# Attention scores of four heads at once, in four row tiles and four PSUM banks, with the context in a lent score bank

**Profiler page.** How to read it: one execution, slowest core, us unless ns; L and a number is a source line. 1 busy time by engine, 2 the same in 40 slices (tenths; PEclk the granted TensorE clock), 3 DMA queues, 4 the chain that set the end, 5 groups by cost and what they waited for, 6 DMA issues and landing times. The chain is left out here.

```text
span 3004.6 us, 50513 instructions
## 1 busy us (share of the span) xinstructions
PE 2781.7 (93%) x17072; PEld 2102.8 (70%) x17088; DVE 1739.5 (58%) x3468; ACT 977.1 (33%) x1968; POOL 1028.6 (34%) x741
## 2 busy tenths in 40 slices
PE   6967999999999999969999999999689999999997
PEld 2425676767777776747787887888567777777775
DVE  8955666656566666656544444443566655665653
ACT  1215666656565666631111111111112111112111
POOL 1004676666666676553101101110332222222210
PEclk9987999999999999989999999999899999999998
DMA  4234453535344453433100000000443333333321
GB/s 163 106 104 154 135 173 123 175 110 172 129 159 154 130 174 121 149 117 99 43 29 15 15 29 29 29 3 12 126 153 95 116 113 108 102 118 105 95 63 35
DMA packets 212679, 306.49 MB, mean 102 GB/s; under 512 B 14266, under 2 KB 93178, under 8 KB 209722
## 3 DMA queue, kind: packets, MB, share of 16 engines
q1 hardware_dynamic: 210682, 299.88, 30.8%
q0 software_dynamic: 1728, 3.16, 0.4%
HBM read 268.94 MB, written 34.05 MB: 101 GB/s over the span
## 5 line engine op out<-in xcount | busy, mean ns | idle before, releaser
L785 POOL TENSOR_TENSOR at_bias<-at_bias,at_mask 128x1024 f32<-128x1024 f32 x224 | 480.1, 2146 | 318.4 <-DMA at_bias<-in_fside_Bx16xSxS 317.3
L1146 DVE CUSTOM_DVE_ANT_0 at_bias<-at_bias,at_bank_score 128x512 f32<-128x512 f32 x512 | 337.6, 685 | 370.2 <-PE at_bank_score L1020 313.5
L882 ACT ACTIVATE at_y<-at_bias,at_nmax 128x512 f32<-128x512 f32 x512 | 364.9, 715 | 54.0 <-PE at_bank_probT L1027 27.0
L1532 POOL TENSOR_SCALAR expert_WH<-expert_stage 128x1024 fp32r<-128x1024 f32 x128 | 165.5, 1293 | 511.0 <-PE expert_bank_out L98 313.0
L1027 PEld LDWEIGHTS at_bank_probT<-at_ident,at_y 128*128 128x128 f32 x2048 | 237.3, 142 | 126.5 <-issue 94.0
L1027 PE MATMUL at_bank_probT<-at_ident,at_y 128*128 128x128 f32 x2048 | 324.5, 282 | 0.0
L1866 DVE CAST ff_gH<-ff_g 128x512 fp32r<-128x512 f32 x128 | 69.4, 542 | 391.9 <-ACT ff_g L1605 391.7
L1605 ACT ACTIVATE expert_g<-expert_bank_hid,expert_b1c 128x512 f32<-128x512 f32 x128 | 88.3, 690 | 622.4 <-PE expert_bank_hid L98 622.4
L1605 ACT ACTIVATE ff_g<-ff_bank_hid,ff_b1c 128x512 f32<-128x512 f32 x128 | 88.3, 689 | 613.7 <-PE ff_bank_hid L98 613.7
L890 ACT ACTIVATE at_probT<-at_bank_probT 128x512 f32<-128x512 f32 x256 | 153.5, 600 | 313.2 <-PE at_bank_probT L1027 313.2
L96 PE MATMUL expert_bank_out<-expert_WH,expert_gH 128*128 128x512 f32 x512 | 204.7, 400 | 19.7 <-DVE expert_gL L1868 19.6
(11 more groups left out here) (319 smaller groups left out, 5876.0 us busy)
## 6 DMA issues: line engine op xcount, KB each, us to landing
at_bias<-in_fside_Bx16xSxS SPq DMA_DIRECT2D x256, 512.0 KB, 3.4
expert_stage<-in_L_cond_Wi SPq DMA_DIRECT2D x128, 256.0 KB, 2.7
expert_stage<-in_L_cond_Wo SPq DMA_DIRECT2D x128, 256.0 KB, 2.9
st_f<-in_x SPq DMA_DIRECT2D x8, 1024.0 KB, 7.0
x_after_layer<-st_y SPq DMA_DIRECT2D x8, 1024.0 KB, 4.8
at_x<-x_after_layer SPq DMA_DIRECT2D x32, 256.0 KB, 4.6
x_after_attention<-at_x SPq DMA_DIRECT2D x32, 256.0 KB, 2.2
ff_x<-x_after_attention SPq DMA_DIRECT2D x32, 256.0 KB, 3.9
```

The source lines that it names most:

```text
L785: pool.tensor_tensor(bias[i % NB][:, :, :], bias[i % NB][:, :, :], mask[:, i // 2 % R, :].unsqueeze(1).to_broadcast([P, 2, S]), ALU.add).t ...
L882: act.activation(prob[u % 2][:, :], bias[u // 2 % NB][:, u % 2, :], ACT.Exp, scale=-1.0, bias=nmax[:, u % 4:u % 4 + 1], accum_out=sums[:, ...
L1146: dve.tensor_tensor_reduce(t, t, pS[u % 2][:, :], -1.0, 3.0e38, ALU.add, ALU.min, nmax[:, u % 4:u % 4 + 1]).then_inc(s_max, 1)
L1532: pool.tensor_scalar(WH[:, f, :], stage[f % 2][:, :], 1.0, 0.0, ALU.mult, ALU.add).then_inc(s_wh, 1)
```

**Starting point.**

| | before |
|---|---|
| median of three runs | 3007.31 us (3006.18 to 3007.44) |
| the profiled execution's own time | 3006.29 us |
| its span | 3004.6 us, 50513 instructions |
| TensorE matmul (PE) busy in the span | 2781.7 us, 93% |
| TensorE weight load (PEld) busy | 2102.8 us, 70% |
| VectorE (DVE) busy | 1739.5 us, 58% |
| ScalarE (ACT) busy | 977.1 us, 33% |
| GpSimd (POOL) busy | 1028.6 us, 34% |
| mean granted TensorE clock | 0.972 of full |

**Computes.**

```python
B, S, D = src.shape                      # 8, 512, 512; N_HEAD 16, HEAD_DIM 32
x = _ln(src) * (1.0 + scale) + shift
q = (x @ Wq + bq).reshape(B, S, N_HEAD, HEAD_DIM).transpose(0, 2, 1, 3)
k = (x @ Wk + bk).reshape(B, S, N_HEAD, HEAD_DIM).transpose(0, 2, 1, 3)
v = (x @ Wv + bv).reshape(B, S, N_HEAD, HEAD_DIM).transpose(0, 2, 1, 3)
scores = jnp.einsum('bhqd,bhkd->bhqk', q / math.sqrt(HEAD_DIM), k)
scores = scores + attention_bias
scores = jnp.where(src_mask, -jnp.inf, scores.astype(jnp.float32))
probs = jax.nn.softmax(scores, axis=-1).astype(v.dtype)
ctx = jnp.einsum('bhqk,bhkd->bhqd', probs, v)
ctx = ctx.transpose(0, 2, 1, 3).reshape(B, S, D)
x = x + (ctx @ Wo + bo)
```

**Change tried.** The scores of all four heads of a block are made at once, each head in its own row tile and its own bank, ahead of the transposes of the third unit of each group; they wait until VectorE has read all four banks and until ScalarE has read the context out of one of them. The context loses its own bank: that of each group is written into 128 columns of score bank 1, ahead of the next scores, and ScalarE copies it out once per group instead of once per chunk. Three projection banks become two, and transposes of x borrow score bank 0. Projection steps come two at a time in the odd units instead of one, one and two; the output projection also comes two and two. The transpose of v moves to the chunk in which v is used, and the copy of its source moves from ScalarE to VectorE. Semaphore counts and the places of the next batch's preparation are moved to match.

```diff
-        pS = [ps(f"score{s}") for s in range(2)]
+        pS = [ps(f"score{s}") for s in range(HC)]
         pT = [ps(f"probT{s}") for s in range(2)]
-        pC = ps("ctx")
-        pJ = [ps(f"proj{s}") for s in range(3)]
+        pJ = [ps(f"proj{s}") for s in range(2)] + [pS[0]]
...
-            def scores(n, p):
-                c, r, j = p // (UC // 2), p // 2 % R, p % 2 * 2
-                if p % (UC // 2) == 0:
+            def scores(n, g):
+                c, r = divmod(g, R)
+                if r == 0:
                     pe.wait_ge(s_ql, n * C + c + 1)
                     pe.wait_ge(s_kl, n * C + c + 1)
-                wait_count(pe, s_max, n * NU + 2 * p)
-                masked = p % NP in ON_PE
-                if p % NP == min(ON_PE):
-                    pe.wait_ge(s_mask, (n + p // NP) * 2 + 2)
-                if masked:
-                    for bank in pS:
-                        pe.matmul(bank[:, :], ident16[:, :], mask[:, r, :], start=True, stop=False)
+                wait_count(pe, s_max, n * NU + HC * g)
+                wait_count(pe, s_cc, n * NG + g - 2)
+                pair = 2 * g % NP
+                if pair == min(ON_PE):
+                    pe.wait_ge(s_mask, (n + g // NG) * 2 + 2)
+                masked = [pair + j // 2 in ON_PE for j in range(HC)]
+                for j in range(HC):
+                    if masked[j]:
+                        pe.matmul(pS[j][:, :], ident16[:, :], mask[:, r, :], start=True, stop=False)
                 parts = ((qH[c % 2], kH[c % 2]), (qL[c % 2], kH[c % 2]), (qH[c % 2], kL[c % 2]))
                 for k, (q, key) in enumerate(parts):
-                    for s in range(2):
-                        rows = slice((j + s) * HD, (j + s + 1) * HD)
-                        mm = pe.matmul(pS[s][:, :], q[rows, r * P:(r + 1) * P], key[rows, :], start=k == 0 and not masked, stop=k == 2)
+                    for j in range(HC):
+                        rows = slice(j * HD, (j + 1) * HD)
+                        mm = pe.matmul(pS[j][:, :], q[rows, r * P:(r + 1) * P], key[rows, :], start=k == 0 and not masked[j], stop=k == 2)
                 mm.then_inc(s_qk, 1)
...
-            def values(n, g):
-
+            def values(n, u, cur):
+
+                g = (u - 8) // HC
                 c, r = divmod(g, R)
+                wait_count(pe, s_max, n * NU + (u + 2 if cur else 0))
+                wait_count(pe, s_cc, n * NG + g)
                 for s in range(2):
                     pe.wait_ge(s_pt[s], n * NP + 2 * g + 2)
                 if r == 0:
                     pe.wait_ge(s_vc, n * C + c + 1)
-                    wait_count(pe, s_cc, n * C + c)
                 for k in range(R):
                     for j in range(HC):
                         d = slice(j * HD, (j + 1) * HD)
-                        mm = pe.matmul(pC[d, r * P:(r + 1) * P], v[c % 2][:, k, d], probT[g % 2][:, j, k, :], start=k == 0, stop=k == R - 1)
+                        mm = pe.matmul(pS[1][d, 0:P], v[c % 2][:, k, d], probT[g % 2][:, j, k, :], start=k == 0, stop=k == R - 1)
                 mm.then_inc(s_pv, 1)
...
-            fill_at = {0: (0,), 2: (1,), 3: (2, 3)}
-            y_at = {12: (0,), 14: (1,), 15: (2, 3)}
-            x_at = {41: 0, 42: 1, 46: 2, 49: 3}
+            q_at, k_at, w_at = {1: (0, 1), 3: (2, 3)}, {5: (0, 1), 7: (2, 3)}, {9: (0, 1), 11: (2, 3)}
+            y_at, x_at = {13: (0, 1), 15: (2, 3)}, {39: 0, 42: 1, 43: 2, 47: 3}
...
-                    if cur and u % 2 == 0 and (u + 2 < NU or nxt):
-                        scores(n, u // 2 + 1)
+                    if cur and u % HC == 2 and (u + 2 < NU or nxt):
+                        if nxt and u in (42, 46, 50):
+                            pe.wait_ge(s_xl, (n + 1) * C + {42: 1, 46: 3, 50: 4}[u])
+                        scores(n, (u + 2) // HC)
                     if cur:
                         transpose_probs(n, u)
...
+                    if u % HC == 0 and (prev or u > 4) and (cur or u <= 4):
+                        values(n, u, cur)
+                    if it == 2 and cur and (prev or c > 0):
+                        transpose_v(n, c, bank(n, "v", c, prev, nxt, cur))
...
-            def copy_ctx(n, c):
-
-                act.wait_ge(s_pv, n * NG + (c + 1) * R)
-                wait_count(act, s_cl, n * C + c)
-                act.activation(pv, pC[:, :], ACT.Copy).then_inc(s_cc, 1)
+            def copy_ctx(n, g):
+
+                c, r = divmod(g, R)
+                act.wait_ge(s_pv, n * NG + g + 1)
+                if r == 0:
+                    wait_count(act, s_cl, n * C + c - 1)
+                act.activation(pv[c % 2][:, r * P:(r + 1) * P], pS[1][:, 0:P], ACT.Copy).then_inc(s_cc, 1)
...
-                    if it == 2 and (prev or c > 0) and (cur or c == 0):
-                        copy_ctx(n, c - 1)
+                    if u % HC == 1 and (prev or u > 5) and (cur or u <= 5):
+                        copy_ctx(n, (u - 9) // HC)
...
-                dve.tensor_tensor_reduce(t, t, pS[u % 2][:, :], -1.0, 3.0e38, ALU.add, ALU.min, nmax[:, u % 4:u % 4 + 1]).then_inc(s_max, 1)
+                dve.tensor_tensor_reduce(t, t, pS[u % HC][:, :], -1.0, 3.0e38, ALU.add, ALU.min, nmax[:, u % 4:u % 4 + 1]).then_inc(s_max, 1)
...
+            def copy_vT(n, c):
+                dve.wait_ge(s_wp, n * C + c + 1)
+                wait_count(dve, s_vp, n * C + c)
+                dve.tensor_scalar(vT[:, :], bank_of("w", c or C)[:, :], bc[:, 2, c % C:c % C + 1], None, ALU.add).then_inc(s_wr, 1)
```

More of the change, by code:

```diff
@@ L552, in attention @@
         y = sb("y", [P, R, S])
-        pv, invx = y[:, 0], y[:, 1]
+        pv, invx = [y[:, 0], sb("pv1", [P, S])[:, :]], y[:, 1]
         prob = [y[:, 2], y[:, 3]]
@@ L604, in attention @@
         s_wr, s_div, s_y = sem("vT_copied"), sem("chunk_divided"), sem("y_part_added")
-        s_qk = sem("score_pairs_done")
+        s_qk = sem("four_scores_done")
         s_max = sem("scores_summed")
@@ L616, in attention @@
         s_st = [sem(f"row{r}_stored") for r in range(R)]
-        uses = [("q", 1, 0), ("k", 1, 1), ("i", -1, 2), ("w", 1, 0), ("y", (-1, 0), 1), ("v", 1, 2), ("y", (-1, 1), 0), ("y", (-1, 2), 1), ("y", (-1, 3), 2),
[4 rows of a table removed]
+        uses = [("v", 0, 1), ("q", 1, 0), ("k", 1, 1), ("i", -1, 0), ("w", 1, 0), ("y", (-1, 0), 0), ("y", (-1, 1), 1), ("y", (-1, 2), 0), ("y", (-1, 3), 1),
[4 rows of a table added]
         at = {(kind, c): k for k, (kind, c, _) in enumerate(uses)}
@@ L633, in present @@
                 return prev if c[0] < 0 else cur
+            if kind == "v":
+                return cur and (prev or c > 0)
             if kind == "i" and c < 0:
@@ L668, in scores_read @@
         def scores_read(eng, n, c):
-            wait_count(eng, s_qk, n * NP + (c - 1) * (UC // 2))
+            wait_count(eng, s_qk, n * NG + (c - 1) * R)
         @blk.sync
@@ L681, in load_bias @@
                 sp.dma_start(bias[i % NB][:, :, :], a["fside_Bx16xSxS_0"][ds(m, 1), h:h + 2, r * P:(r + 1) * P, :].rearrange("a h p k -> (a p) h k")).then_inc(s_bias[i % NB], 16)
-            row_out, row_in = (14, 16, 18, 19), (17, 20, 22, 23)
+            row_out, row_in = (15, 16, 17, 18), (18, 19, 20, 21)
             def load_x(n, slot, r):
@@ L775, in make_mask @@
                     pool.wait_ge(s_bm, n * NM)
-                    pool.wait_ge(s_qk, (n - 1) * NP + max(ON_PE) + 1)
+                    pool.wait_ge(s_qk, (n - 1) * NG + max(ON_PE) // 2 + 1)
                 pool.sem_inc(s_passed, 1)
@@ L786, in add_mask @@
                                    ALU.add).then_inc(s_bm, 1)
-            scale_shift_at = (32, 33, 34, 35, 36, 37, 38, 39)
+            scale_shift_at = (29, 30, 31, 32, 33, 34, 35, 36)
             pool.wait_ge(s_id, 2)
@@ L811, in body @@
                         add_mask(m, i)
-                    if nxt and u == 29:
+                    if nxt and u == 27:
                         power(n + 1)
@@ L819, in body @@
                                          inv[:, :, :].rearrange("p j r -> p r j").unsqueeze(3).to_broadcast([P, R, HC, HD])).then_inc(s_invx, 1)
-                    if it == 7 and (prev or c > 0) and (cur or c == 0):
+                    if it == 8 and (prev or c > 0) and (cur or c == 0):
                         k = (c - 1) % 2
@@ L824, in body @@
                         pool.sem_inc(s_passed, 1)
-                        pool.tensor_copy(cH[k][:, :], pv).then_inc(s_ch, 1)
+                        pool.tensor_copy(cH[k][:, :], pv[k]).then_inc(s_ch, 1)
                         pool.wait_ge(s_ch, n * C + c)
-                        pool.tensor_tensor(cL[k][:, :], pv, f32(cH[k][:, :]), ALU.subtract).then_inc(s_cl, 1)
+                        pool.tensor_tensor(cL[k][:, :], pv[k], f32(cH[k][:, :]), ALU.subtract).then_inc(s_cl, 1)
                     if nxt and u in scale_shift_at:
@@ L863, in k_high @@
                 act.activation(kH[c % 2][:, :], bank_of("k", c or C)[:, :], ACT.Identity, bias=bc[:, 1, c % C:c % C + 1]).then_inc(s_kh, 1)
```

(67 more changed lines are left out.)

**Estimate beforehand.** The prediction took TensorE to bound the attention and summed 3007 - 109 (scores) - 10 (projection starts) + 26 (new waits) = 2914 us, with a range of 2885 to 2965 us.

**Outcome.** The edit saved 4.0% of the run time.

The changed kernel takes 2890.03 us (median of four runs, 2885.74 to 2894.69) against 3007.38 us: 117 us less; the ratio of the means is 0.9602 with a 95% interval of 0.9572 to 0.9631. The prediction said 2914 us in a range of 2885 to 2965 us. The profiled execution took 2885.74 us.

What follows compares the result with a forecast made beforehand.

Steps and rivals of the forecast that it cites:

- What bounds the attention: In the attention, TensorE is the limit, busy 99.84 of 100 us, so work taken off it comes off the end.
- Four row tiles at the pace of two: In the attention's scores, four heads cost about 0.95 us instead of 1.80; 128 groups save 109 us.
- New waits of 26 us: In the attention, waits on the single set of score banks and lent context bank add 0.2 us per group, 26 us.
- 10 us for fewer starts of projections: Projections in pairs start 8 times a chunk instead of 12, about 0.08 us each; 32 chunks save some 10 us.
- The strongest way to the other side, two row tiles at a time: In the scores, row tiles run only two at a time, a group still costs 1.80 us: about 3023 us; slower 0.07.

**Why the prediction was right, and where its sum was off.**

**The main cause.** The kernel became 117 us faster because TensorE, which sets the time of the attention, makes the scores of four heads in the time in which it made those of two. In the trace before, two heads took 0.90 us in three steps 0.23 us apart; in the trace after, four heads take 0.90 us in the same three steps. There are 128 groups of four heads, and 0.90 us less in each is 115 us; summed over the whole trace, the scores took 115.6 us less. With two row tiles instead of four, and the same instructions, banks and order, the kernel took 2970.86 us against 2890.03 us: 81 us of the gain hang on the four row tiles alone.

**What bounds the attention: right.** The prediction read from the busy times that TensorE is the limit (99.84 of 100 us at a granted clock of 1.00) and that work taken off it comes off the end. The stretch of the attention shrank by 121.8 us, and the kernel by 117 us. VectorE, ScalarE and GpSimd rose to between 68 and 74 us in 100, near the 71 to 76 us that were forecast, and did not become the limit.

**Four row tiles at the pace of two: right, with the size a little low.** The prediction drew it from a pair's steps of 0.23 us, which it set against 0.31 us for one full-height matmul. Those 0.31 us belong to the first step of a projection; the step that follows takes 624.84 - 624.61 = 0.23 us in the trace after. So a pair's step is as long as a full-height one and not shorter, and it still follows that two row tiles run at the same time. That four would do the same was assumed, and it held. The prediction allowed 0.95 us for four heads, and they took 0.90 us: 115 us instead of 109. This gain has two parts. Three steps of 0.23 us less are 0.69 us, 88 us in 128 groups. The other 0.21 us of a block is what the block takes beside its steps, for getting in and out of the row tiles; it is paid once instead of twice, 27 us. Both parts were put back together by holding the two pairs of heads apart with the transposes of one unit's probabilities: 3034.49 us, 144 us more, of which 115 us are the two parts, 12 us are slower transposes between the pairs, and 17 us are not traced to single waits. "Different tiles can execute LdWeights and Matmul in parallel", says the Trainium skill in "TensorEngine Tiling (Array Packing)", section "Key Properties", and the trace agrees, with four matmuls in a step of 0.23 us. The same section says that a change of tiling mode drains TensorE; the 0.21 us that each block shows beside its steps agrees with that, though no run here separates the drain from other costs of the switch.

**New waits of 26 us: wrong, and the main reason why the forecast lay 24 us too high.** The step put 0.2 us in each group on the single set of score banks and the context lent to one of them. Measured, TensorE waited 11.2 us for that bank, in nine waits in 128 groups, and the other waits fell from 35.3 to 20.5 us, because the 19.9 us that projections waited for the parts of the next batch's x are gone. The sum of waits moved from 35.3 to 31.7 us, 4 us less instead of 26 us more. Three of the four parts of x now go through a lent score bank, and three of the four come two or three units earlier; which of the two took the wait away was not tried.

**10 us for fewer starts of projections: wrong; a start costs nothing.** The step took 0.31 - 0.23 = 0.08 us for each start of a projection, 4 starts less in each of 32 chunks. The first step of a projection does take 0.08 us more, but the transposes ahead of it take as much less. Four transposes behind a block of scores take 623.22 - 622.81 = 0.41 us in the trace before, where a projection follows, and 623.51 - 623.02 = 0.49 us in the trace after, where other transposes follow; these are also the medians over the attention. With the first step of 0.31 us behind the one and a further step of 0.23 us in place of it for the other, both come to 0.72 us. With the projection steps in pairs alone, in the kernel before, the time was 3004.63 us, within noise of the 3006.25 us beside it. That kernel also met a wait of 8.0 us for a bank that VectorE had yet to read, so the time by itself would leave the term open; the two traces put it at about nothing. So the sum came 10 us nearer to the result by luck: without this term it would have been 2924 us.

**The strongest way to the other side, two row tiles at a time: did not come about.** It would have left 1.80 us for four heads and about 3023 us; the trace has 0.90 us, and the run in which only two row tiles were in use cost 81 us.

The sum with what was measured: 115 us for the scores, nothing for starts and 4 us for waits make 119 us, against 122 us by the stretch of the attention and 117 us by the medians. What is left is within a few microseconds and is not told apart.

**What to carry to other kernels.**

Where TensorE is the limit and matmuls contract over 32 rows, look in the timeline at how many share one step, and give each of four row tiles its own bank: the step stayed as long here, and each block that is not entered saves its way in and out too. Pay for the banks by lending them in the time in which they stand empty, and check the lent bank by who waits for it (here 11 of 937 us). Before a price goes into the sum for a first step that looks dear, look whether the work ahead of it is shorter by as much. To undo such a packing in an experiment, use fewer row tiles; a new order of the same instructions need not undo it.

**What the runs showed of the hardware that was not expected.**

TensorE ran matmuls in other row tiles ahead of matmuls that stand before them in the program. With heads 0 and 1 through all three products first in the program, and then heads 2 and 3, the block still took 0.91 us in three steps of four, and the kernel 2891.14 us against 2890.03 us. If matmuls started only in the order of the program, the second pair could not have begun before the last product of the first, five steps instead of three, at least 2 x 0.23 us x 128 = 59 us more. The Trainium skill, "TensorE: Matmul & The Clock Gate", section "The mechanism", says that matmuls keep strict order in start and end and that only weight loads are pulled ahead. By that rule those 59 us would have shown; they did not, and the measurement decides.

When the four matmuls of a step had only two row tiles, two to a tile, the later steps were 0.47 us apart, twice 0.23 us: what ran at once followed the number of row tiles, not the number of banks, of which there were four in both.
